# Decoder kernel on one core: the transposes of the softmax probabilities, their evictions and the weighing of the values, taken in another order

## The chip, the cores and the metric

The kernel runs on one core of a Trainium2 chip (TensorE for matmuls and transposes, VectorE, ScalarE, GpSimd, and SyncE for most DMA issues). The metric is device time in microseconds (us) of one execution; the median of several runs counts. The lines and records below name the engines PE (TensorE matmul), PEld (TensorE weight load), DVE (VectorE), ACT (ScalarE), POOL (GpSimd) and SP (SyncE).

## The reference

One decoder layer on x of 4 batches x 512 tokens x 512 features, with a layer norm after each of three parts: an RWKV mixer (a scan over time), an adjacency gate made from a second input (a top-k of similarities, a sigmoid, symmetrised), and an attention block with a mixture of experts. Nothing but the attention matters here. It has 16 heads of 128 features per batch:

```python
q = q * cos + _rotate_half(q) * sin
k = k * cos + _rotate_half(k) * sin
scores = jnp.einsum('bhqd,bhkd->bhqk', q, k) / math.sqrt(HD)
scores = jnp.where(causal[None, None], scores, jnp.finfo(jnp.float32).min)
probs = jax.nn.softmax(scores.astype(jnp.float32), axis=-1).astype(q.dtype)
out = jnp.einsum('bhqk,bhkd->bhqd', probs, v)
```

The mask is causal, so of the 512 x 512 probabilities only ten of the sixteen 128 x 128 blocks are computed.

## The kernel before

The stages follow each other: mixer products and scans first (to about 265 us), then for each of the four batches the attention (16 heads in 4 groups of 4) and the experts. The next batch's mixer scans and its top-k search ("search", "decide" on VectorE, "count" on ScalarE) are woven into a batch's attention by hand: every engine has its own program, written in the order in which it is to run, and the programs meet only through semaphores. Batch 3, the last, has nothing woven in.

A group of four heads runs on TensorE as follows (lines 1533 to 1568). It projects queries and keys of head 0 and 1 (`project_qk`, products of three matmuls each). Then, for each head hh: `scores` (line 1466, plus the causal mask by line 1468); something that fills the time in which the softmax is made (hh = 0: the values of the whole group; hh = 1 and 2: queries and keys of head hh + 1; hh = 3: the output projection of the heads that are finished); `transpose_probs`; `weigh_values`. After head 3 come the rest of the output projection (two token tiles of head 2, then head 3, lines 1564 and 1568), which waits for head 3's weighed values to be evicted, and VectorE's adding of the result (line 1245), which frees the banks for the next group's first projections.

The softmax of a head: VectorE takes row maxima (`maxima`, line 996), ScalarE exponentiates (`exps`, line 783), VectorE normalises (`normalise`, line 1004; semaphore s_Pn when all four query tiles are done). `Pr[t]` holds the probabilities of query tile t against key blocks 0 to t.

`transpose_probs` (lines 1480 to 1490) makes ten 128 x 128 transposes into three PSUM banks. Key block 0 has four query tiles and goes to bank SA, block 1 has three and goes to bank SB, block 3 has one and goes to SB's last quarter, block 2 has two and goes to the first half of bank SC. In the kernel before they go SA, SB, SC, and the semaphore s_T counts one per bank. ScalarE evicts them in `pt_out` (lines 785 to 792) with four copies: 512 columns (line 787), 384 (789), 128 (790) and 256 (792), and s_PT counts three. `weigh_values` (lines 1492 to 1500) multiplies the value block j with `PT[j]` into columns j x 128 to 512 of bank PV, accumulating over j in the order 0, 1, 3, 2, each after its count of s_PT. A float32 matmul is two matmul records in the trace, so a head has eight records at line 1498.

What stands around it on ScalarE: ahead of `pt_out` comes `swapped` for head hh + 1 when hh is 1 or 2 (lines 772 and 774, waits for the projection that TensorE made just before the transposes), the values' evictions when hh is 0 (line 869; in batches 0 to 2 an exponential of the mixer, line 708, stands between the third and the fourth of them), or only counts or nothing when hh is 3. Behind it come counts, and `ot_out` (lines 797 and 799), which evicts PV and lets GpSimd make the low part (line 572). SyncE and GpSimd have no instruction in the part changed.

The next head's `scores` wait for VectorE's rotated queries and keys (s_rope, line 980), which come from `swapped`, GpSimd's product with the sines (line 556) and VectorE.

Of the kernel before, what the change touches and what calls it, by code (L numbers as in the profile page):

```python
# [25 lines left out]
P = 128  # L26
B, T, D = 4, 512, 512
C = D // P
TC = T // P
# [119 lines left out]
def decoder(nc, dram, out):  # L149
# [5 lines left out]
    with ExitStack() as ctx:  # L155
        def sb(name, shape, dt=F32, stack=ctx):
            return stack.enter_context(nc.sbuf_tensor(name, shape, dt))

        def sem(name):
            return ctx.enter_context(nc.semaphore(name))  # L160
# [4 lines left out]
        ident = sb("ident", [P, P])  # L165
# [37 lines left out]
        PrPT = sb("PrPT", [P, 20 * P])  # L203
# [19 lines left out]
        fo = xn  # L223
        tx = PrPT[:, 0:TC * D].rearrange("p (t d) -> p t d", t=TC)
        Pr = [PrPT[:, P * (t * (t + 1) // 2):P * ((t + 1) * (t + 2) // 2)] for t in range(TC)]
        PT = [PrPT[:, P * o:P * (o + TC - j)] for j, o in enumerate((10, 14, 17, 19))]
        cmp_ = rc[:, 1, 0:3 * TC * E * E].rearrange("p (a t e j) -> p a t e j", a=3, t=TC, e=E)
        combT = rc[0:E, 0, :]

# [22 lines left out]
        ps = ctx.enter_context(nc.psum_tensor("ps", [P, 8, 512], F32))  # L252
        PJ, SA, SB, SC, PV = 0, 4, 5, 6, 7
# [74 lines left out]
        s_T = sem("T")  # L328
        s_PT = sem("PT")
        s_PV = sem("PV")  # L330
# [317 lines left out]
        def _(act):  # L648
# [135 lines left out]

            def pt_out(n):
                act.wait_ge(s_T, 3 * n + 1)
                nc.scalar.copy(PT[0], ps[:, SA, :]).then_inc(s_PT, 1)  # L787
                act.wait_ge(s_T, 3 * n + 2)
                nc.scalar.copy(PT[1], ps[:, SB, 0:3 * P])
                nc.scalar.copy(PT[3], ps[:, SB, 3 * P:T]).then_inc(s_PT, 1)  # L790
                act.wait_ge(s_T, 3 * n + 3)
                nc.scalar.copy(PT[2], ps[:, SC, 0:2 * P]).then_inc(s_PT, 1)

            def ot_out(n, g, hh):
                act.wait_ge(s_Os, n + 1)
# [47 lines left out]
            for b in range(B):  # L843
                more = b + 1 < B
                for g in range(NG):
# [13 lines left out]
                    for hh in range(GH):  # L859
                        n = 4 * G + hh  # L860
                        exps(n)
                        if f"scored{hh}" in at:
                            count(b + 1)
                        if hh == 3 and "again" in at:
                            count(b + 1)
                        if hh == 0:
                            for t in range(TC):
                                act.wait_ge(s_V, 4 * G + 4 + t + 1)
                                nc.scalar.copy(Vg[:, t, :], ps[:, PJ + t, :]).then_inc(s_Ve, 1)
                                if more and t == 2:  # L870
                                    exponentials(4 * b + 4 + g)
                        if 1 <= hh < 3:
                            swapped(G, g, hh + 1, 0)
                            swapped(G, g, hh + 1, 1)
                        pt_out(n)
                        if b == 0 and n0 + hh - 1 not in AHEAD:
                            weight_hi(n0 + hh - 1)
                        if f"weighed{hh}" in at:
                            count(b + 1)
                        ot_out(n, g, hh)  # L880
# [486 lines left out]
        def _(pe):  # L1367
            mm = nc.tensor.matmul
            tr = nc.tensor.transpose
# [47 lines left out]
            def product(dst, terms, first=True, last=True):  # L1417

                for j, (ah, al, bh, bl) in enumerate(terms):
                    start, stop = first and j == 0, last and j == len(terms) - 1  # L1420
                    mm(dst, ah, bh, start=start, stop=False, skip_group_check=True)  # L1421
                    mm(dst, ah, bl, start=False, stop=False, skip_group_check=True)  # L1422
                    ins = mm(dst, al, bh, start=False, stop=stop, skip_group_check=True)  # L1423
                return ins
# [54 lines left out]

            def transpose_probs(n):  # L1480
                pe.wait_ge(s_Pn, n + 1)
                for t in range(TC):
                    ins = tr(ps[:, SA, t * P:(t + 1) * P], Pr[t][:, 0:P], ident[:, :])
                ins.then_inc(s_T, 1)
                for t in range(1, TC):
                    tr(ps[:, SB, (t - 1) * P:t * P], Pr[t][:, P:2 * P], ident[:, :])
                tr(ps[:, SB, 3 * P:T], Pr[3][:, 3 * P:T], ident[:, :]).then_inc(s_T, 1)
                for t in range(2, TC):
                    ins = tr(ps[:, SC, (t - 2) * P:(t - 1) * P], Pr[t][:, 2 * P:3 * P], ident[:, :])
                ins.then_inc(s_T, 1)  # L1490

            def weigh_values(G, n, hh):
                if hh == 0:
                    pe.wait_ge(s_Ve, 4 * G + 4)
                pe.wait_ge(s_OT, n + 1)
                for i, j in enumerate((0, 1, 3, 2)):
                    pe.wait_ge(s_PT, 3 * n + (1, 2, 2, 3)[i])
                    ins = mm(ps[:, PV, j * P:T], Vg[:, j, hh * P:(hh + 1) * P], PT[j], start=(i == 0),  # L1498
                             stop=(i == 3), skip_group_check=True)
                ins.then_inc(s_PV, 1)  # L1500
# [35 lines left out]
            for b in range(B):  # L1536
                more = b + 1 < B
                for g in range(NG):
# [3 lines left out]
                    for hh in range(GH):  # L1542
                        n = 4 * G + hh
                        scores(n, hh)
                        if hh == 0:
                            values(b, g)
                        elif hh < 3:
                            project_qk(b, g, hh + 1)
                        else:
                            ready(b, g, 3)  # L1550
                            pe.wait_ge(s_rope, 8 * G + 10)
                            pe.wait_ge(s_Os, n + 1)
                            project_out((0, 1), range(TC))
                            pe.wait_ge(s_Os, n + 2)
                            project_out((2,), (0, 1))
                        transpose_probs(n)
                        weigh_values(G, n, hh)
# [18 lines left out]
                for k in range(C):  # L1576
                    pe.wait_ge(s_xs, 8 * b + k + 5)
                    ins = product(ps[0:E, SA, :], [(wgh[:, k, :], wgl[:, k, :], xh[:, k, :], xl[:, k, :])],
                                  first=k == 0, last=k == C - 1)
# [41 lines left out]
                for t in range(TC):  # L1621
                    ins = tr(ps[:, SC, t * E:(t + 1) * E], combT[:, t * P:(t + 1) * P], ident[0:E, 0:E])
# [5 lines left out]
                for e in range(1, E):  # L1628
                    if e == 1:
                        expert_in(1, range(2))  # L1630
                        pe.wait_ge(s_ye, 20 * b + 6)
                        for t in range(TC):
                            ins = tr(ps[0:E, SB, t * P:(t + 1) * P], lg[:, 5, t, :], ident[:, :])
# [84 lines left out]
```

## Time and profile before

| | |
|---|---|
| median of 3 runs | 1919.38 us (1912.27 to 1921.51) |
| the profiled execution | 1917.31 us, its span 1915.5 us |
| PE busy | 1783.2 us (93%) |
| DVE busy | 1331.5 us (70%) |
| ACT busy | 979.0 us (51%) |
| POOL busy | 690.2 us (36%) |
| TensorE's granted clock, mean | 0.983 of full |

Busy shares are means over stages. "Idle before" of a group of instructions is the time in which the engine had nothing running just ahead of them, with what released them. Ends of matmuls are modelled: a transpose of 128 columns is shown as 0.27 us long although the next one starts 0.11 us later, so that an idle time of PE is counted from a modelled end.

### The profile page before, as it was taken

What the parts mean: (1) busy time and instruction counts of PE and PEld (TensorE: products, weight loads), DVE (VectorE), ACT (ScalarE), POOL (GpSimd) and SP (SyncE); (2) the same over time, 40 slices, a digit from 0 to 9 for tenths busy, and PEclk for the clock granted to TensorE, in tenths of its full rate; (3) what the DMA queues carried; (4) which work ended last, traced back from release to release, by engine and by line L of the source; (5) the groups of instructions that cost most, each with busy time, mean ns of one, the idle gap of its engine ahead of it and who ended that gap; (6) DMA issues with size and microseconds to landing.
All of it is one profiled execution on the core that took longest, in us unless ns stands there. A gap on an engine that the chain in (4) does not pass through costs nothing.

```text
span 1915.5 us, 22124 instructions
## 1 busy us (share of the span) xinstructions
PE 1783.2 (93%) x7392; PEld 1281.7 (67%) x7392; DVE 1331.5 (70%) x2654; ACT 979.0 (51%) x2022; POOL 690.2 (36%) x468
## 2 busy tenths in 40 slices
PE   8987988898989899999999999999999999999798
PEld 3433466676756676777767876777767877777576
DVE  6998887878776669878776598877865353434422
ACT  5656365666654446656643455655642344444222
POOL 3667333535463423323322223423412222222122
PEclk9998999999999899999999999999999999999999
DMA  7767544154374644233254533323344442332341
GB/s 293 280 216 278 203 155 174 72 182 170 111 297 152 238 163 163 97 148 141 96 220 154 214 111 148 132 105 148 131 167 148 171 154 89 132 132 88 132 145 53
DMA packets 38417, 306.69 MB, mean 160 GB/s; under 512 B 4624, under 2 KB 5008, under 8 KB 20640
## 3 DMA queue, kind: packets, MB, share of 16 engines
q1 hardware_dynamic: 35712, 286.36, 39.9%
q10 hardware_dynamic: 2592, 18.93, 2.8%
q8 instruction: 58, 0.95, 0.2%
q14 instruction: 55, 0.45, 0.1%
HBM read 230.82 MB, written 74.45 MB: 159 GB/s over the span
## 4 chain that ended last, share of the span: by engine, by line
PE 60%; DVE 17%; ACT 7%; DVEq 7%; POOL 5%; issue 3%; DMA 1%; ACTq 0%; POOLq 0%; SPq 0%
PE ps L1421 12%; PE ps L1423 12%; PE ps L1422 12%; PE ps L1466 7%; PE ps L1498 5%; POOL sh L556 2%; DVEq L112 2%; PE ps L1413 2%; PE ps L1402 2%; DVE qk L980 2%; DVE m L109 2%; PE ps L1564 2%; DVE PrPT L1004 2%; DVE wkv L1094 1%; DVEq L110 1%
## 5 line engine op out<-in xcount | busy, mean ns | idle before, releaser
L1421 PE MATMUL ps<-xh,w 128*128 128x512 f32 x768 | 304.7, 397 | 6.0 <-ACT rc L888 2.7
L556 POOL TENSOR_TENSOR sh<-sh,rope 128x512 f32<-128x512 f32 x128 | 185.6, 1451 | 324.2 <-ACT sh L774 271.3
L1423 PE MATMUL ps<-xh,w 128*128 128x512 f32 x768 | 300.2, 391 | 0.0
L1422 PE MATMUL ps<-xl,w 128*128 128x512 f32 x768 | 300.0, 391 | 0.0
L783 ACT ACTIVATE PrPT<-ps,nmax 128x128 f32<-128x128 f32 (+3 forms) x256 | 132.5, 526 | 134.2 <-DVE nmax L996 133.3
L735 ACT ACTIVATE signs<-tk,cand,sgn 128x512 bf16<-128x512 f32 x186 | 150.6, 816 | 81.0 <-DVE cand L1035 62.3
L1421 PE MATMUL ps<-w,oh 128*128 128x512 f32 x448 | 181.5, 405 | 6.1 <-POOL ol L577 3.7
L1498 PE MATMUL ps<-PrPT,Vg 128*128 128x512 f32 (+3 forms) x512 | 159.6, 456 | 27.2 <-ACT PrPT L787 24.1
L1466 PE MATMUL ps<-qk 128*128 128x128 f32 (+3 forms) x512 | 172.4, 457 | 13.4 <-DVE qk L980 13.4
L572 POOL TENSOR_TENSOR ol<-of,oh 128x512 fp32r<-128x512 f32 x64 | 83.0, 1296 | 274.7 <-ACT oh L799 274.7
L1421 PEld LDWEIGHTS ps<-xh,w 128*128 128x128 f32 x768 | 144.5, 188 | 50.6 <-issue 9.9
L1422 PE MATMUL ps<-w,oh 128*128 128x512 f32 x448 | 175.9, 393 | 0.0
L1423 PE MATMUL ps<-w,ol 128*128 128x512 f32 x448 | 175.8, 392 | 0.0
L772 ACT ACTIVATE sh<-ps,vec 64x512 f32<-64x512 f32 x128 | 87.8, 686 | 162.9 <-PE ps L1423 162.4
L577 POOL TENSOR_TENSOR ol<-of,oh 128x512 fp32r<-128x512 f32 x64 | 82.2, 1286 | 234.8 <-ACT oh L905 234.7
L1423 PEld LDWEIGHTS ps<-xh,w 128*128 128x128 f32 x768 | 144.5, 188 | 31.1
L1422 PEld LDWEIGHTS ps<-xl,w 128*128 128x128 f32 x768 | 144.6, 188 | 28.3
L996 DVE TENSOR_REDUCE nmax<-ps 128x1 f32<-128x128 f32 (+3 forms) x256 | 113.5, 484 | 68.4 <-PE ps L1468 64.2
L1498 PEld LDWEIGHTS ps<-PrPT,Vg 128*128 128x128 f32 x512 | 84.9, 196 | 91.3 <-issue 50.5
L109 DVE MAX8 m<-tk 128x8 f32<-128x512 f32 x200 | 137.4, 687 | 6.7 <-ACT simst L684 1.5
L111 DVE MATCH_REPLACE8 tk<-m,tk 128x512 f32<-128x512 f32 x200 | 135.2, 676 | 0.3 <-issue 0.3
L980 DVE TENSOR_TENSOR qk<-rc,sh 128x512 f32<-128x512 f32 x128 | 102.3, 800 | 42.8 <-POOL sh L556 39.5
(198 smaller groups left out, 3666.9 us busy)
## 6 DMA issues: line engine op xcount, KB each, us to landing
w<-w_scratch SPq DMA_DIRECT2D x78, 2048.0 KB, 8.0
w_scratch<-w SPq DMA_DIRECT2D x18, 2048.0 KB, 10.4
ws<-in_wset SPq DMA_DIRECT2D x36, 512.0 KB, 5.8
kvr_scratch<-h SPq DMA_DIRECT2D x48, 256.0 KB, 5.7
w_scratch<-w ACTq DMA_DIRECT2D x6, 2048.0 KB, 12.2
wkv<-kvr_scratch SPq DMA_DIRECT2D x16, 768.0 KB, 4.5
qk<-in_wset ACTq DMA_DIRECT2D x10, 512.0 KB, 6.1
sim_scratch<-simst SPq DMA_DIRECT2D x4, 1024.0 KB, 9.2
```

The lines of the kernel that those rows point to most:

```text
L109: v.max(m8[:, t, :], tk[:, t, :])
L111: v.match_replace(tk[:, t, :], m8[:, t, :], tk[:, t, :], NEG)
L556: tt(sh[:, a, :], sh[:, a, :], rope[:, 1, :], ALU.mult).then_inc(s_rs, 1)
L735: ins = A(signs[:, t - 2, :], tk[:, t, :], ACT.Sign, bias=cand[:, t:t + 1].bitcast(F32), scale=sgn[:, t:t + 1], accum_out=cnt[:, t:t + 1])
L783: A(Pr[t], s_tile(t), ACT.Exp, bias=nmax[:, t:t + 1], accum_out=rsum[:, t:t + 1]).then_inc(s_P, 1)
L980: v.tensor_tensor(qk[:, hh % 2, a, :], rc[:, a, :], sh[:, a, :], ALU.add).then_inc(s_rope, 1)
L996: v.tensor_reduce(nmax[:, t:t + 1], s_tile(t), AX.X, ALU.max, negate=True).then_inc(s_nm, 1)
L1421: mm(dst, ah, bh, start=start, stop=False, skip_group_check=True)
L1422: mm(dst, ah, bl, start=False, stop=False, skip_group_check=True)
L1423: ins = mm(dst, al, bh, start=False, stop=stop, skip_group_check=True)
L1466: mm(dst, q[:, t * P:(t + 1) * P], k[:, 0:(t + 1) * P], start=True, stop=False, skip_group_check=True)
L1498: ins = mm(ps[:, PV, j * P:T], Vg[:, j, hh * P:(hh + 1) * P], PT[j], start=(i == 0), stop=(i == 3), skip_group_check=True)
```

## The change

The ten transposes go in the order SC, SB, SA instead of SA, SB, SC. ScalarE evicts in the same new order. Key blocks 1 and 3, which fill bank SB together, are evicted by one copy of 512 columns instead of two of 384 and 128; for that, block 3 now lies right behind block 1 in SBUF: blocks 0, 1, 3, 2 start at 10, 14, 17 and 18 times 128 columns, and `PT13` is the 512 columns of blocks 1 and 3. The values are weighed in the order of key blocks 2, 1, 3, 0, so that the first matmul (start) writes 256 columns of bank PV and the last one 512, where before the first wrote 512 and the last 256. The semaphores keep their numbers: three counts of s_T and three of s_PT per head.

```diff
-        PT = [PrPT[:, P * o:P * (o + TC - j)] for j, o in enumerate((10, 14, 17, 19))]
+        PT = [PrPT[:, P * o:P * (o + TC - j)] for j, o in enumerate((10, 14, 18, 17))]
+        PT13 = PrPT[:, P * 14:P * 18]
...
             def pt_out(n):
                 act.wait_ge(s_T, 3 * n + 1)
+                nc.scalar.copy(PT[2], ps[:, SC, 0:2 * P]).then_inc(s_PT, 1)
+                act.wait_ge(s_T, 3 * n + 2)
+                nc.scalar.copy(PT13, ps[:, SB, :]).then_inc(s_PT, 1)
+                act.wait_ge(s_T, 3 * n + 3)
                 nc.scalar.copy(PT[0], ps[:, SA, :]).then_inc(s_PT, 1)
-                act.wait_ge(s_T, 3 * n + 2)
-                nc.scalar.copy(PT[1], ps[:, SB, 0:3 * P])
-                nc.scalar.copy(PT[3], ps[:, SB, 3 * P:T]).then_inc(s_PT, 1)
-                act.wait_ge(s_T, 3 * n + 3)
-                nc.scalar.copy(PT[2], ps[:, SC, 0:2 * P]).then_inc(s_PT, 1)
...
             def transpose_probs(n):
                 pe.wait_ge(s_Pn, n + 1)
-                for t in range(TC):
-                    ins = tr(ps[:, SA, t * P:(t + 1) * P], Pr[t][:, 0:P], ident[:, :])
+                for t in range(2, TC):
+                    ins = tr(ps[:, SC, (t - 2) * P:(t - 1) * P], Pr[t][:, 2 * P:3 * P], ident[:, :])
                 ins.then_inc(s_T, 1)
                 for t in range(1, TC):
                     tr(ps[:, SB, (t - 1) * P:t * P], Pr[t][:, P:2 * P], ident[:, :])
                 tr(ps[:, SB, 3 * P:T], Pr[3][:, 3 * P:T], ident[:, :]).then_inc(s_T, 1)
-                for t in range(2, TC):
-                    ins = tr(ps[:, SC, (t - 2) * P:(t - 1) * P], Pr[t][:, 2 * P:3 * P], ident[:, :])
+                for t in range(TC):
+                    ins = tr(ps[:, SA, t * P:(t + 1) * P], Pr[t][:, 0:P], ident[:, :])
                 ins.then_inc(s_T, 1)
...
-                for i, j in enumerate((0, 1, 3, 2)):
+                for i, j in enumerate((2, 1, 3, 0)):
                     pe.wait_ge(s_PT, 3 * n + (1, 2, 2, 3)[i])
```

## Rows read from the trace of the kernel before

**Rows 1.** The page: part 1, busy times; part 4, the chain by engine.
```profile
PE 1783.2 (93%) x7392; PEld 1281.7 (67%) x7392; DVE 1331.5 (70%) x2654; ACT 979.0 (51%) x2022; POOL 690.2 (36%) x468
...
PE 60%; DVE 17%; ACT 7%; DVEq 7%; POOL 5%; issue 3%; DMA 1%; ACTq 0%; POOLq 0%; SPq 0%
```

**Rows 2.** The waits: waiting engine and line, releaser: us in total, times, longest.
```profile
PE ps L1498 <- ACT PrPT L787: 24.1, 35, 2.8
...
PE ps L1483 <- DVE PrPT L1004: 22.5, 22, 3.1
...
PE ps L1466 <- DVE qk L980: 13.4, 23, 1.3
```

**Rows 3.** Instructions on tile PrPT: count, duration in ns (min/median/max), first and last start.
```profile
L787 ACT COPY PrPT<-ps x64: 561/586/647, 272.1 to 1789.7; 128x512 f32<-128x512 f32 x64
L789 ACT COPY PrPT<-ps x64: 470/485/551, 272.6 to 1790.1; 128x384 f32<-128x384 f32 x64
L790 ACT COPY PrPT<-ps x64: 267/283/349, 273.0 to 1790.5; 128x128 f32<-128x128 f32 x64
L792 ACT COPY PrPT<-ps x64: 383/403/465, 273.1 to 1790.7; 128x256 f32<-128x256 f32 x64
```

**Rows 4.** Timeline: start, duration, record [idle before]; batch 3, a head hh = 1.
```profile
1553.80 0.60 PE L1483 MATMUL ps<-ident,PrPT 128*128 128x128 f32 x4
...
1554.71 0.59 ACT L787 COPY PrPT<-ps 128x512 f32<-128x512 f32 x1
1555.19 0.48 ACT L789 COPY PrPT<-ps 128x384 f32<-128x384 f32 x1
1555.44 2.40 PE L1498 MATMUL ps<-PrPT,Vg 128*128 128x512 f32 x8 [0.39 <-ACT PrPT L787]
1555.56 0.28 ACT L790 COPY PrPT<-ps 128x128 f32<-128x128 f32 x1
1555.72 0.40 ACT L792 COPY PrPT<-ps 128x256 f32<-128x256 f32 x1
```

**Rows 5.** Timeline; batch 3, the head hh = 3 of the same group.
```profile
1579.05 0.60 PE L1483 MATMUL ps<-ident,PrPT 128*128 128x128 f32 x4
...
1579.69 0.59 ACT L787 COPY PrPT<-ps 128x512 f32<-128x512 f32 x1 [5.29 <-PE ps L1483]
...
1580.42 2.40 PE L1498 MATMUL ps<-PrPT,Vg 128*128 128x512 f32 x8
...
1582.91 0.69 ACT L797 ACTIVATE of<-ps,vec 128x512 f32<-128x512 f32 x1 [1.81 <-PE ps L1498]
...
1584.34 2.11 PE L1564 MATMUL ps<-w,oh 128*128 128x512 f32 x8 [0.17 <-ACT oh L799]
```

**Rows 6.** Timeline; batch 3, the head hh = 0 of the same group.
```profile
1542.27 0.59 ACT L869 COPY Vg<-ps 128x512 f32<-128x512 f32 x1 [2.13 <-PE ps L1423]
...
1542.75 0.59 ACT L787 COPY PrPT<-ps 128x512 f32<-128x512 f32 x1
...
1543.48 2.40 PE L1498 MATMUL ps<-PrPT,Vg 128*128 128x512 f32 x8 [0.16 <-ACT PrPT L787]
```

**Rows 7.** Timeline of PE; batch 1, from a head hh = 1 to the next.
```profile
880.81 2.40 PE L1498 MATMUL ps<-PrPT,Vg 128*128 128x512 f32 x8 [0.38 <-ACT PrPT L787]
883.80 0.38 PE L1466 MATMUL ps<-qk 128*128 128x128 f32 x1 [0.59 <-DVE qk L980]
...
892.92 0.66 PE L1483 MATMUL ps<-ident,PrPT 128*128 128x128 f32 x4 [0.77 <-DVE PrPT L1004]
```

**Rows 8.** Timeline of PE; batch 0, heads hh = 3 of the second and the fourth group.
```profile
398.80 3.96 PE L1498 MATMUL ps<-PrPT,Vg 128*128 128x512 f32 x8 [2.31 <-ACT PrPT L787]
...
559.27 2.40 PE L1498 MATMUL ps<-PrPT,Vg 128*128 128x512 f32 x8 [2.19 <-ACT PrPT L787]
```

**Rows 9.** Windows: from:to, length, PE busy (x), granted clock, DMA share, GB/s; same two heads.
```profile
398.80:401.80 3.00, 3.00 (x4) 0.50 0.27 106
559.30:561.60 2.30, 2.30 (x9) 1.00 1.02 420
```

## The prediction, made before the changed kernel was run

> **What bounds the kernel now.** I read the busy shares first, then the chain of waits, then the list of waits, and last the timeline of single heads. TensorE is busy 93% of the span, and the chain that ended last runs 60% on it, 17% on VectorE and 7% on ScalarE [rows 1]. So time is to be had where TensorE stands still in the attention. The reader is to see three such places in the list of waits [rows 2]: the weighing of the values waits for the first eviction (24.1 us in 35 waits), the transposes wait for the normalised probabilities (22.5 us), and the scores wait for the rotated queries and keys (13.4 us). The change works on the first alone. What it gains there is kept only where neither of the other two follows before the gain has reached something TensorE-bound; else it is handed to that wait.
>
> **How a head runs, and when the weighing can start.** In a head hh = 1 of batch 3 [rows 4] the copy of 512 columns starts at 1554.71 and takes 0.59, and the first weighing matmul starts at 1555.44: 0.14 us from the end of a copy to the matmul that waits for it. The eight records then run through in 2.40, so nothing but the start of the first decides their end. The copies overlap a little: 0.48 us from the start of the 512-wide one to the next, that is 0.11 less than its length. A transpose starts every 0.11 us (four are shown in 0.60, one in 0.27).
>
> The change replaces the first copy of 512 columns (586 ns median) by one of 256 (403 ns) [rows 3]. Where ScalarE starts it at the same moment as before, because it was busy till then, the weighing starts 0.586 - 0.403 = 0.18 us earlier. Where ScalarE was free and waited for the transposes, it also starts after two of them rather than four.
>
> **What could take this back inside the head.** The second matmul needs the merged copy. It starts 0.40 - 0.11 = 0.29 us after the first copy and lands at 0.29 + 0.59 + 0.14 = 1.02 us; TensorE has finished block 2 at 0.40 + 0.14 + 0.48 (256 of 1280 columns of 2.40) = 1.02. That just fits: a loss of 0 to 0.02. The third copy lands at 0.29 + 0.48 + 0.59 + 0.14 = 1.50, TensorE wants it at 1.02 + 0.96 (512 of 1280 columns) = 1.98, so it has 0.48 to spare although it is now the wide one. The trace of before shows no matmul inside a head that waits for an eviction: what such a wait costs beyond the 0.14 counted already I bound by 0 and by one more such hand-over, 0.14, and half of the 0.11 at which transposes with their weight loads follow each other, so 0 to 0.2 per wait; I take 0.02, since arrival and demand are even.
>
> The ScalarE copies themselves: before 0.48 + 0.37 + 0.16 + 0.40 (starts in [rows 4]), after 0.29 + 0.48 + 0.59. Both end within 0.05 us of each other, so nothing behind `pt_out` on ScalarE (counts, `ot_out`) is later. No transpose, no matmul, no column is added or taken: TensorE's own work is the same, and SyncE's and GpSimd's programs are untouched. The moved semaphore counts are all waited for by the same instructions in line, so no instruction waits for one that is queued behind it.
>
> **The sum, by kind of head.** There are 64 heads, 16 of each kind, 4 of each in a batch.
>
> hh = 3: in batches 1 to 3 ScalarE is free (it waited 5.29 us) and TensorE starts weighing 1.37 us after its first transpose [rows 5]. After the change the second transpose is shown to end at 0.11 + 0.27 = 0.38, the copy follows 0.04 later as in the row, and would let the matmul start at 0.42 + 0.40 + 0.14 = 0.96. TensorE itself is not through its ten transposes before 10 x 0.11 = 1.10; so it starts at 1.10, 0.27 earlier. The merged copy: six transposes, 5 x 0.11 + 0.27 + 0.04 = 0.86, plus 0.59 + 0.14 = 1.59, against 1.10 + 0.48 = 1.58. I take 0.25. Behind it stands a chain with no slack: eviction of the weighed values (starts at 1582.91), its cast, and TensorE waiting 0.17 us for it at 1584.34. So all of it is kept: 12 heads x 0.25 = 3.0 us. In batch 0 ScalarE comes late here (TensorE waits 2.2 to 2.3 us [rows 8], 2.8 in the longest), so only the shorter copy counts: 4 x 0.18 = 0.7 us.
>
> hh = 0: the last eviction of the values stands ahead on ScalarE, which starts the next copy 0.48 behind it [rows 6]; the transposes of SC are ready by then, so this start does not move, and the gain is 0.18. The scores of head 1 follow with queries and keys made long ago. 16 x 0.18 = 2.9 us, kept.
>
> hh = 1 and 2: in all batches ScalarE is either busy with `swapped` or starts at once, a gain of 0.18 to 0.27 in the head. In batches 0 to 2 the next scores wait for VectorE anyway (0.59 us in [rows 7], 1.3 in the longest of [rows 2]), and what they wait for began with the projection ahead of the transposes, not with the weighing. So 24 of these 32 heads give nothing. In batch 3 nothing is woven in, no such wait is in the trace, and 8 x 0.18 = 1.5 us are kept.
>
> Together 3.0 + 0.7 + 2.9 + 1.5 = 8.1 us. The profiled execution took 1917.31 us (span 1915.5 and 1.8 around it), which is 2.1 below the median of 1919.38; the sum brings it to 1909.2, and the median to 1911.3, 0.42% less.
>
> A rule weighed against the row: the Trainium skill's page "ScalarE: Activation LUTs" (section "Step-by-step: what each stage is for") says that ScalarE takes 0.833 ns per element and lane whatever the function. By it 256 columns less would be 0.21 us rather than the 0.18 of the rows, and the 28 heads (16 + 4 + 8 above) in which only the copy's length counts would give 0.8 us more in all. The measured copies decide here.
>
> **Rivals.**
>
> Absorbed: in batches 0 to 2 the gains of hh = 0 are handed to VectorE as well. For it: in those batches VectorE carries the search, and after head 0's weighing the next transposes wait for the probabilities in many groups (0.77 us in [rows 7] is such a wait, one head later). Against it: the probabilities of head 1 come from scores that would themselves be earlier. If it holds, 12 x 0.18 = 2.2 us go, and with the half of hh = 3 of batches 1 and 2 (8 x 0.25 / 2 = 1.0) the median comes to 1914.5.
>
> Clock: in batch 0 TensorE waits 2.31 us ahead of the weighing of one hh = 3 head and then runs it at a granted clock of 0.50, which is 1.2 GHz, in 3.96 us for what elsewhere takes 2.40; in another it waits 2.19 and runs at 1.00, which is 2.4 GHz [rows 8, 9]. The change cuts these waits by 0.18. Three of the four hh = 3 heads of batch 0 are slow like that. If two of them stay at full clock, 2 x 1.56 = 3.1 us more are gained, if three 4.7: medians of 1908.2 and 1906.6. Against it: two single rows are no law, and the fall may come elsewhere as easily. The Trainium skill's page "TensorE: Matmul & The Clock Gate" (section "HAM oscillation — how this bites in real kernels") says that a wait between matmul groups can re-throttle the array, so that the next group starts cold; the trace agrees in these heads, and shows the full clock behind waits of 0.1 to 0.4 us.
>
> The other side, a second and a third wait: the merged copy is on the edge (1.02 against 1.02). The point from which it decides is the merged copy landing 0.18 us later than TensorE's demand; from there the new wait eats what the shorter first copy gave. A hand-over from ScalarE to a weight load within a running group of matmuls that costs 0.2 us, twice in each head, would make 0.4 - 0.2 = 0.2 us of loss in each of the 40 heads that count: +8 us, 1927.4. Against it: the second hand-over has 0.48 us to spare, so it would need a price of its own that no row shows.
>
> No effect: ScalarE is not where I think at the moment of the first copy, TensorE's ten transposes and the chain of weight loads set the start, and nothing moves: 1919.4. Rows 4 and 6 speak against it, as TensorE visibly waits there for the copy.
>
> **How the numbers follow.** Forecast (1911.3): 0.45. Absorbed (1914.5): 0.2. Clock (about 1907): 0.17. Second wait (1927): 0.08. No effect (1919): 0.1. About 0.5% (9.6 us) is what a measurement of this kernel can tell from no change; the forecast lies just inside it. Faster by more than that: 0.4 of the forecast's cases, 0.9 of the clock's, a tenth of the absorbed ones, together 0.35. Slower by more: most of the second wait and what a drift of the median adds, 0.09. The rest, 0.56, is within 0.5%. The range from 1903 to 1921 takes in the clock's gain at its largest with the spread of the runs below it, and no effect above it; the second wait and a part of the tails are left out.
>
> **What would show it.** In a batch 3 head hh = 1 the first weighing matmul should start 0.2 us after the last transpose's modelled end instead of 0.39, in hh = 0 and hh = 3 without any idle time; the idle time of TensorE ahead of the weighing should fall from 24.1 us to about 18, most of it left in batch 0. Inside the eight records there should be no gap: their 2.40 should stay. In batches 1 and 2 the wait of the scores for VectorE after hh = 1 should grow by just what the weighing gains (0.59 to about 0.8). It would be wrong if the eight records take 2.5 or more (the merged copy late), or if TensorE's waits for VectorE grow after hh = 0 too.

## The result, and the profile after

The changed kernel takes 1907.36 us (median of 6 runs, 1904.35 to 1909.74) against 1918.81 us (1912.27 to 1921.51, 6 runs) beside it: a ratio of 0.9945, 95% interval 0.9928 to 0.9962. That is 11.5 us less by the medians and 0.55% by the ratio, where 8.1 us (0.42%) and 1911.3 were forecast. The interval of the ratio is 7.3 to 13.8 us, so the forecast gain lies in it as well. The profiled execution took 1904.6 us.

The page of the changed kernel: parts 1 and 4, and its group of the weighing from part 5.

```profile
PE 1777.0 (93%) x7392; PEld 1274.8 (67%) x7392; DVE 1331.6 (70%) x2654; ACT 976.2 (51%) x1958; POOL 691.4 (36%) x468
...
PE 59%; DVE 17%; ACT 7%; DVEq 7%; POOL 5%; issue 3%; DMA 2%; ACTq 1%; POOLq 0%; SPq 0%
...
L1498 PE MATMUL ps<-PrPT,Vg 128*128 128x256 f32 (+3 forms) x512 | 156.1, 449 | 16.9 <-ACT PrPT L788 16.9
```

Against [rows 1], PE has the same number of records, and ACT has 64 records fewer. PE's busy time is 6 us less, but 5 us of this are a matter of counting: the weighing now starts before the modelled end of the last transpose, and over the 64 heads the two overlap by 5.3 us where they overlapped by 0.2. TensorE's mean granted clock is 0.983 in both profiled executions. The list of waits of the changed kernel, to be read beside [rows 2]:

```profile
PE ps L1483 <- DVE PrPT L1004: 23.1, 22, 3.1
...
PE ps L1466 <- DVE qk L980: 19.3, 23, 1.6
...
PE ps L1498 <- ACT PrPT L788: 16.9, 25, 2.4
```

The weighing waits 7.2 us less (24.1 to 16.9), and the scores 5.9 us more for VectorE (13.4 to 19.3): where heads hh = 1 and 2 of batches 0 to 2 gained, the next wait took it. These idle times count from modelled ends and so do not add up to the gain; the starts do. These are the same three kinds of head in batch 3 as in [rows 4, 5, 6], from the timeline of the changed kernel: hh = 0, then hh = 1, then hh = 3. The first line stands ahead of [rows 6] in the kernel before: the transposes of its head hh = 0.

```profile
1542.07 0.60 PE L1483 MATMUL ps<-ident,PrPT 128*128 128x128 f32 x4
```

```profile
1533.55 0.38 PE L1483 MATMUL ps<-ident,PrPT 128*128 128x128 f32 x2
...
1534.22 0.38 ACT L788 COPY PrPT<-ps 128x256 f32<-128x256 f32 x1
...
1534.75 2.40 PE L1498 MATMUL ps<-PrPT,Vg 128*128 128x256 f32 x8
...
1545.09 0.38 PE L1483 MATMUL ps<-ident,PrPT 128*128 128x128 f32 x2
...
1546.00 0.37 ACT L788 COPY PrPT<-ps 128x256 f32<-128x256 f32 x1
1546.27 0.59 ACT L790 COPY PrPT<-ps 128x512 f32<-128x512 f32 x1
1546.52 2.40 PE L1498 MATMUL ps<-PrPT,Vg 128*128 128x256 f32 x8 [0.17 <-ACT PrPT L788]
1546.75 0.60 ACT L792 COPY PrPT<-ps 128x512 f32<-128x512 f32 x1
...
1570.05 0.38 PE L1483 MATMUL ps<-ident,PrPT 128*128 128x128 f32 x2
...
1570.47 0.37 ACT L788 COPY PrPT<-ps 128x256 f32<-128x256 f32 x1 [4.92 <-PE ps L1483]
...
1571.14 2.40 PE L1498 MATMUL ps<-PrPT,Vg 128*128 128x256 f32 x8
```

In hh = 1 the weighing starts 1.43 us after the first transpose instead of 1.64, in hh = 3 1.09 instead of 1.37, in hh = 0 1.20 instead of 1.41 (1543.48 - 1542.07). The eight records still take 2.40, without a gap: the merged copy is in time. The first copy starts at the same distance as before in hh = 1 (0.91) and earlier in hh = 3 (0.42 instead of 0.64).

The profiled pair differs by 12.9 us in its spans (1915.5 and 1902.6), and not all of that is the change. From the first transposes of a batch's first head to those of its last, the batches 0 to 3 take 4.0, 1.7, 1.6 and 2.7 us less. The rest, 2.9 us, lies ahead of, between and behind these stretches, and there the times swing both ways: from the last transposes of batch 1 to the first of batch 2 it is 154.90 us before and 151.24 after, from batch 2 to batch 3 149.76 and 152.70. The granted clock of these windows swings with them (0.97 against 1.00, behind the busy time and the count of PE). The kernel before:

```profile
1000.00:1130.00 130.00, 126.46 (x546) 0.97 0.41 152
...
1400.00:1535.00 135.00, 132.27 (x572) 1.00 0.40 147
```

and the changed kernel:

```profile
1000.00:1130.00 130.00, 125.93 (x569) 1.00 0.46 167
...
1400.00:1535.00 135.00, 132.27 (x580) 0.97 0.35 126
```

Only the last head hh = 3 of each batch, some 0.27 us, carries the change into these stages. A single pair of executions can so be off by some 3 us for reasons that have nothing to do with the order, and the stretches inside the attention are the better measure of it.

### The profile page after: what moved, and what is told of

It is laid out like the page before. It is cut to its first block, busy times and chain, and to the rows that moved or that the text cites. A ratio compares the mean times of both kernels' runs of the same rounds, so it can differ in the third digit from the quotient of the medians.

```text
span 1902.6 us, 22060 instructions
## 1 busy us (share of the span) xinstructions
PE 1777.0 (93%) x7392; PEld 1274.8 (67%) x7392; DVE 1331.6 (70%) x2654; ACT 976.2 (51%) x1958; POOL 691.4 (36%) x468
## 4 chain that ended last, share of the span: by engine, by line
PE 59%; DVE 17%; ACT 7%; DVEq 7%; POOL 5%; issue 3%; DMA 2%; ACTq 1%; POOLq 0%; SPq 0%
PE ps L1421 13%; PE ps L1423 12%; PE ps L1422 12%; PE ps L1466 7%; PE ps L1498 4%; POOL sh L557 3%; PE ps L1402 3%; DVEq L112 2%; PE ps L1413 2%; DVE qk L980 2%; DVE m L109 2%; PE ps L1564 2%; DVE PrPT L1004 2%; ACT signs L736 1%; DVE wkv L1094 1%
## 5 line engine op out<-in xcount | busy, mean ns | idle before, releaser
L1466 PE MATMUL ps<-qk 128*128 128x128 f32 (+3 forms) x512 | 172.6, 457 | 19.3 <-DVE qk L980 19.3
L1498 PE MATMUL ps<-PrPT,Vg 128*128 128x256 f32 (+3 forms) x512 | 156.1, 449 | 16.9 <-ACT PrPT L788 16.9
L973 DVE SCALAR_TENSOR_TENSOR rc<-ps,vec,rope 128x512 f32<-128x512 f32 x128 | 95.5, 746 | 39.6 <-ACT sh L775 39.6
```

The lines of the kernel that those rows point to most:

```text
L1466: mm(dst, q[:, t * P:(t + 1) * P], k[:, 0:(t + 1) * P], start=True, stop=False, skip_group_check=True)
```

## The experiments

Ratios are to the kernel before on the same chip, with their 95% intervals. The runs of the first two groups of kernels were made in two sittings, in which the kernel before had medians of 1917.84 and 1917.28 us.

**The order alone, and the merging alone.** Only the order (e1), with the copy of bank SB split as before:

```diff
-                nc.scalar.copy(PT13, ps[:, SB, :]).then_inc(s_PT, 1)
+                nc.scalar.copy(PT[1], ps[:, SB, 0:3 * P])
+                nc.scalar.copy(PT[3], ps[:, SB, 3 * P:T]).then_inc(s_PT, 1)
```

> The new order of transposes, evictions and matmuls, but blocks 1 and 3 evicted by two copies (384, then 128) as in the kernel before. Theory A (the short first copy and its early transposes make the gain, the merging only keeps the second matmul from waiting): first weighing matmul as early as in the changed kernel (1.42 us after the first transpose where ScalarE is busy, 1.09 where it is free), but the second block's data lands 0.29 + 0.37 + 0.28 + 0.14 = 1.08 us after the first copy's start against a demand at about 1.00 to 1.02, so a gap of 0.05 to 0.1 us inside the eight records; in 40 heads that count 2 to 4 us slower than the changed kernel, about 1910. Rival B (the merging is worth half or more): 1913 to 1915, gaps of 0.2 us.

Measured: 1908.66 us, ratio 0.9945 (0.9925 to 0.9966). Only the merging (e2), in the order of the kernel before and with block 3 right behind block 1 in SBUF:

```diff
                 act.wait_ge(s_T, 3 * n + 2)
-                nc.scalar.copy(PT[1], ps[:, SB, 0:3 * P])
-                nc.scalar.copy(PT[3], ps[:, SB, 3 * P:T]).then_inc(s_PT, 1)
+                nc.scalar.copy(PT13, ps[:, SB, :]).then_inc(s_PT, 1)
```

> The order of the kernel before (SA, SB, SC; weighed 0, 1, 3, 2), with the one merged copy of SB. Theory A: the weighing waits only for the first copy, which stays 512 wide, so the first matmul stays at 1.64 and 1.36 us after the first transpose and the time stays within 1 us of the kernel before (1918 to 1919). Rival B: one instruction less on ScalarE per head is worth something by itself: 3 us or more faster.

Measured: 1918.18 us, ratio 1.0001 (0.9988 to 1.0013). The weighing in both, in the timeline of a batch 3 head hh = 1; first the kernel with the order alone:

```profile
1551.05 2.45 PE L1499 MATMUL ps<-PrPT,Vg 128*128 128x256 f32 x8 [0.17 <-ACT PrPT L788]
```

and the kernel with the merging alone:

```profile
1554.92 2.40 PE L1498 MATMUL ps<-PrPT,Vg 128*128 128x512 f32 x8 [0.38 <-ACT PrPT L788]
```

The order moves the start of the weighing (idle time 0.17 instead of 0.38), the merging does not. The split copies lengthen the eight records by 0.05 to 0.06 (2.45), as expected; that is 2.3 us in 40 heads, too little for these intervals to show. So the gain is the order's, and the merging by itself is worth nothing that was measured. Theory A holds.

**The merged copy made late (e5).** An idle ScalarE copy ahead of the merged one:

```diff
                 act.wait_ge(s_T, 3 * n + 2)
+                nc.scalar.copy(ps[:, SC, 2 * P:T], ps[:, SB, 0:2 * P])
                 nc.scalar.copy(PT13, ps[:, SB, :]).then_inc(s_PT, 1)
```

> The changed kernel with one more ScalarE copy (256 columns, SB to the unused half of SC, read by nobody) between the first and the merged copy, so that the merged one starts 0.26 us later, 0.26 past TensorE's demand. Theory A (a late merged copy costs just its lateness): a gap of 0.25 to 0.3 us inside the eight records (first to last 2.05 to 2.1 us instead of 1.80), so the whole gain of the first copy is eaten where ScalarE is busy (heads hh = 0, and hh = 1 and 2 of batch 3) and most of it where it is free: 7 to 10 us slower than the changed kernel, about 1916. Rival (the prediction's second-wait price, 0.2 us for each hand-over inside a running group on top of the lateness): gap of 0.45 and more, 1925.

Measured: 1916.13 us, ratio 1.0000 (0.9987 to 1.0013), 8.9 us above the changed kernel run beside it (1907.19). From its timeline, a batch 3 head hh = 1:

```profile
1550.51 0.37 ACT L788 COPY PrPT<-ps 128x256 f32<-128x256 f32 x1
1550.78 0.38 ACT L790 COPY ps<-ps 128x256 f32<-128x256 f32 x1
1551.03 2.69 PE L1499 MATMUL ps<-PrPT,Vg 128*128 128x256 f32 x8 [0.17 <-ACT PrPT L788]
1551.09 0.59 ACT L791 COPY PrPT<-ps 128x512 f32<-128x512 f32 x1
```

The start is as in the changed kernel, the eight records take 2.69 instead of 2.40. The merged copy starts 0.58 after the first instead of 0.27, 0.31 later, and costs 0.29. A wait inside a running group of matmuls thus costs its lateness and nothing on top. This prices the rival on the other side: the whole gain can be lost to it, but it needs the copy to be late; the hand-over of 0.2 us that the prediction put in its range is not there.

**The parts of the kernel (e3, e4).** The change in batch 0 alone:

```diff
             def pt_out(n):
+                if n < 16:
...
+                else:
...
```

(and likewise the transposes and the order of the weighing; for the other kernel the condition is n >= 16).

> The change in the 16 heads of batch 0 alone, the other 48 as in the kernel before. Theory C (in batch 0 the shorter waits keep TensorE at 2.4 GHz in the second and third group's head hh = 3): 2 x 1.6 us from the clock and 4 x 0.2 from the shorter copy, hh = 0 handed to VectorE: 3.5 to 4.5 us faster, about 1914.5 to 1915.5, and in the profile the eight records of both heads in 2.4 us. Rival D (the clock in these heads is chance, it falls in some executions of either kernel): under 1.5 us faster, and one of the two heads or another one slow in the profile.

Measured: 1915.3 us, ratio 0.9983 (0.9968 to 0.9997), that is 3.3 us with an interval of 0.6 to 6.1, which holds the numbers of theory C and of rival D. In its profile both heads in question take 2.40.

> The change in the 48 heads of batches 1 to 3 alone. Both theories: batch 0 unchanged with its slow heads; hh = 3: 12 x 0.27, hh = 0: 12 x 0.20, hh = 1 and 2 of batch 3: 8 x 0.16, together 3.2 + 2.4 + 1.3 = 6.9 us faster, about 1912. Theory C: this and the batch 0 kernel's gain add up to the whole (11.5 us); rival D: they miss it by 3 us or so, which would then be drift of the clock elsewhere.

Measured: 1908.57 us, ratio 0.9952 (0.9933 to 0.9971), that is 9.2 us with an interval of 5.6 to 12.8. The 6.9 us lie inside, the point is above them. In the trace the changed batches 1 to 3 are 1.5, 1.7 and 3.2 us shorter between their first and last transposes (255.62, 257.03 and 243.77 against 257.13, 258.75 and 246.96), 6.4 us, and the last heads hh = 3 add some 0.8: 7.2 us by the trace, close to what was expected. The two parts add up to 12.5 us in their ratios, and the whole is 10.6: they are additive within what these runs can tell. Whether batch 0's part came from the clock is not decided by the time; that needed the next pair.

**TensorE kept busy where it stands still (e6, e9).** Matmuls into PV, overwritten by the weighing, in the changed kernel (e6) and in the kernel before (e9):

```diff
             def transpose_probs(n):
+                if n == 14:
+                    pe.wait_ge(s_OT, n + 1)
+                    for _ in range(3):
+                        mm(ps[:, PV, :], ident[:, :], rope[:, 0, :], start=True, stop=True)
                 pe.wait_ge(s_Pn, n + 1)
...
                 pe.wait_ge(s_OT, n + 1)
+                if n in (3, 7, 11, 15):
+                    for _ in range(2):
+                        mm(ps[:, PV, :], ident[:, :], rope[:, 0, :], start=True, stop=True)
```

> The changed kernel with matmuls whose result is overwritten put where TensorE would stand still longest in batch 0: two of 512 columns before the weighing in the four heads hh = 3, three before the transposes of the last group's head hh = 2. Theory C (the clock falls to 1.2 GHz only because TensorE stands still there): the eight records take 2.2 us in all of these heads, also in the first group's (about 4.0 in the changed kernel), 2 to 3 us faster than the changed kernel, about 1905. Rival D (the fall has another cause): no difference, or slower by the added 1.7 us where they don't fit.

Measured: 1904.45 us (1903.49 to 1905.94), ratio 0.9938 (0.9924 to 0.9953).

> The same filling in the kernel before. Theory C: the heads that ran at 1.2 GHz (3.96 to 4.48 us for eight records) take 2.40, so 2 + 1.6 + 1.6 = 5 us faster, about 1913. Rival D: no difference. If theory C holds, what the change gained by the clock in batch 0 (3.3 us in its profile) is shown to be no property of the new order itself.

Measured: 1912.99 us, ratio 0.9978 (0.9968 to 0.9989). And the changed kernel once more:

> The changed kernel once more, unedited, for its time beside the other runs on this chip and a second profile. Both theories: 1906 to 1909. Theory C: in the second and third group's head hh = 3 of batch 0 the eight records take 2.2 us again. Rival D: one of them is slow in this profile.

Measured: 1907.19 us, ratio 0.9951 (0.9935 to 0.9966). The weighing in heads hh = 3 of batch 0's first three groups, from the timeline of the kernel before with filling, to be read beside [rows 8]; ahead of it the same heads of the first and third group in the kernel before:

```profile
319.23 4.48 PE L1498 MATMUL ps<-PrPT,Vg 128*128 128x512 f32 x8 [2.84 <-ACT PrPT L787]
...
477.20 4.01 PE L1498 MATMUL ps<-PrPT,Vg 128*128 128x512 f32 x8 [2.31 <-ACT PrPT L787]
```

With filling:

```profile
317.61 2.43 PE L1505 MATMUL ps<-PrPT,Vg 128*128 128x512 f32 x8 [1.03 <-ACT PrPT L787]
...
395.05 2.43 PE L1505 MATMUL ps<-PrPT,Vg 128*128 128x512 f32 x8 [0.51 <-ACT PrPT L787]
...
471.85 2.43 PE L1505 MATMUL ps<-PrPT,Vg 128*128 128x512 f32 x8 [0.51 <-ACT PrPT L787]
```

All three run in 2.43 instead of 4.48 (first group), 3.96 and 4.01, at a granted clock of 1.00 (2.4 GHz) where it had been 0.50 (1.2 GHz): the fall came with TensorE's standing still, and theory C holds for this. The expected 5 us came out as 4.2 (interval 2.1 to 6.1). In the changed kernel the filling gives 2.5 us by the ratios, as expected, but the intervals of the two ratios overlap. This is the fastest kernel with the whole computation.

The filling does not take every fall out of batch 0. In the first group of the changed kernel the filling matmuls themselves met the lower clock, at a granted 0.50 from 315.2 to 318.6, and took 3.44 us where they take 1.88 in the kernel before, so that the weighing began 4.56 us after the first transpose instead of 3.94:

```profile
315.44 3.44 PE L1502 MATMUL ps<-rope,ident 128*128 128x512 f32 x4
```

In the kernel before with filling the clock fell at 540.5, in the last group's scores, after a wait of 2.39 us for VectorE, and that cost 1.5 us.

The pair says what the change is worth with the falls in the heads hh = 3 gone or nearly so: 0.9978 to 0.9938, 7.7 us, or 8.5 by the medians. The unfilled pair of the same sitting gives 9.4 by the ratio and 10.1 by the medians. The difference, 1 to 2 us, points to the clock's share, but each of these numbers is uncertain by some 3 us, and the share is chance in each execution. The same two heads (second and third group) in the changed kernel and in its second profile; first the changed kernel:

```profile
398.37 2.40 PE L1498 MATMUL ps<-PrPT,Vg 128*128 128x256 f32 x8 [2.11 <-ACT PrPT L788]
...
475.06 2.40 PE L1498 MATMUL ps<-PrPT,Vg 128*128 128x256 f32 x8 [2.10 <-ACT PrPT L788]
```

and the same kernel again:

```profile
395.23 2.40 PE L1498 MATMUL ps<-PrPT,Vg 128*128 128x256 f32 x8 [2.10 <-ACT PrPT L788]
...
471.90 3.44 PE L1498 MATMUL ps<-PrPT,Vg 128*128 128x256 f32 x8 [2.10 <-ACT PrPT L788]
```

After the same wait of 2.10 the records take once 2.40 and once 3.44. So the sign that was set down for rival D, one of the two heads slow, came too: standing still makes the fall possible, and it does not come each time. All unfilled profiles, these two heads each: with the weighing of the kernel before, 3.96 and 4.01; 4.02 and 4.05 (e4); 3.64 and 2.40 (e2); 2.40 and 2.40 (e10, below). With the new order, 2.40 and 2.40; 2.40 and 3.44; 2.40 and 2.40 (e3); 3.42 and 2.44 (e1); 2.69 and 4.05 (e5, of which 0.29 are its late copy); 2.40 and 2.40 (e11, below). The clock fell in 5 of 8 heads with the old order and in 3 of 12 with the new. That points to the shorter wait making it rarer, but a fourth-group head of e1 fell too after a wait of 1.96 (4.08 us), and the numbers are too few: that the change itself moves the clock is not shown.

**Why hh = 0 gave nothing in batch 0 (e10, e11).** The prediction kept 0.18 us of each hh = 0 head in all batches. In batch 0 it is not there: from the transposes of hh = 0 to those of hh = 1 in the second group the kernel before takes 366.71 - 352.90 = 13.81 us, the changed one 366.48 - 352.70 = 13.78. Timeline of the kernel before, VectorE and GpSimd and the transposes:

```profile
357.83 5.67 POOL L566 TENSOR_TENSOR w<-ws,w 128x1024 fp32r<-128x1024 f32 x2
...
362.85 2.05 DVE L1004 TENSOR_SCALAR PrPT<-PrPT,rinv 128x128 f32<-128x128 f32 x2
363.45 1.30 POOL L572 TENSOR_TENSOR ol<-of,oh 128x512 fp32r<-128x512 f32 x1
...
364.70 1.35 POOL L556 TENSOR_TENSOR sh<-sh,rope 128x512 f32<-128x512 f32 x1
...
365.05 1.60 DVE L1004 TENSOR_SCALAR PrPT<-PrPT,rinv 128x384 f32<-128x384 f32 x2
...
366.71 0.55 PE L1483 MATMUL ps<-ident,PrPT 128*128 128x128 f32 x3 [0.81 <-DVE PrPT L1004]
```

and of the changed kernel:

```profile
357.61 5.66 POOL L567 TENSOR_TENSOR w<-ws,w 128x1024 fp32r<-128x1024 f32 x2
...
362.40 2.27 DVE L1004 TENSOR_SCALAR PrPT<-PrPT,rinv 128x128 f32<-128x128 f32 x2
363.22 1.30 POOL L573 TENSOR_TENSOR ol<-of,oh 128x512 fp32r<-128x512 f32 x1
...
364.48 1.34 POOL L557 TENSOR_TENSOR sh<-sh,rope 128x512 f32<-128x512 f32 x1
...
364.82 1.60 DVE L1004 TENSOR_SCALAR PrPT<-PrPT,rinv 128x384 f32<-128x384 f32 x2
...
366.48 0.44 PE L1483 MATMUL ps<-ident,PrPT 128*128 128x128 f32 x2 [1.03 <-DVE PrPT L1004]
```

The transposes of hh = 0 are 0.20 earlier in the changed kernel. VectorE starts the normalisation 0.45 us earlier, so 0.25 more than that, but takes 2.27 instead of 2.05 and loses it again; elsewhere the same two instructions take 0.55. GpSimd's subtraction for the weights (L566) starts and ends 0.22 earlier, as the group as a whole. Record by record, VectorE's first three normalisations end at 363.58, 364.90 and 366.26 in the kernel before, each 0.08 to 0.21 behind the end of one GpSimd instruction: the subtraction for the weights, the one for the low part (L572) and the product with the sines (L556). In the changed kernel the distances are the same. The suspicion: VectorE stands behind GpSimd, instruction by instruction, and the long subtraction makes GpSimd late enough for that. So GpSimd's two subtractions were replaced by fills with zeros:

```diff
                     pool.wait_ge(s_wh, 2 * m + hf + 1)
+                    if short:
+                        nc.gpsimd.memset(wl[:, slot, 2 * hf:2 * hf + 2, :].rearrange("p c n -> p (c n)").bitcast(F32), 0.0).then_inc(s_split, 1)
+                        continue
...
-                        weight_lo(n0 - 1)
+                        weight_lo(n0 - 1, short=True)
```

> The kernel before, but in head hh = 0 of each group of batch 0 GpSimd fills the low part of one weight matrix with zeros (two fills of 1024 columns) rather than computing it (two subtractions, 5.7 us), so a part of the weights' low halves is left out. Theory E (in batch 0 the normalisation of head hh = 1 on VectorE stands behind GpSimd's long subtraction, and the transposes behind it): the first two normalisations of hh = 1 take about 0.55 us instead of 2.05, the transposes' wait of 0.81 us goes or shrinks, and the way from the transposes of hh = 0 to those of hh = 1 (13.81 us in the second group) gets 0.8 us or more shorter. Rival F (VectorE's own queue of search steps is the bound): the two normalisations and the wait stay. Time: 0 to 4 us faster.

Measured: 1910.1 us, ratio 0.9967 (0.9953 to 0.9982).

> The changed kernel with the same zeros in place of the same low parts. Theory E: here the gain of hh = 0 is no longer taken back: the way from the transposes of hh = 0 to those of hh = 1 is 0.15 to 0.21 us shorter than in the kernel before with the same zeros, where between the two kernels with the full subtraction it differs by 0.03. Rival F: it differs by 0.03 here too.

Measured: 1900.69 us, ratio 0.9918 (0.9899 to 0.9937); the kernel before had 1917.78 beside both. From the kernel before with the zeros:

```profile
350.93 0.49 PE L1486 MATMUL ps<-ident,PrPT 128*128 128x128 f32 x3
...
355.85 1.83 POOL L567 MEMSET w<- 128x1024 f32 x2
...
360.88 0.55 DVE L1007 TENSOR_SCALAR PrPT<-PrPT,rinv 128x128 f32<-128x128 f32 x2
...
363.80 0.38 PE L1486 MATMUL ps<-ident,PrPT 128*128 128x128 f32 x2
```

and from the changed kernel with the zeros:

```profile
351.02 0.38 PE L1486 MATMUL ps<-ident,PrPT 128*128 128x128 f32 x2
...
363.66 0.38 PE L1486 MATMUL ps<-ident,PrPT 128*128 128x128 f32 x2
```

The normalisation takes 0.55, no wait stands ahead of the transposes, and the way is 12.87 us before and 12.64 after: 0.23 shorter, where it was 0.03. In all four groups it is 0.19 to 0.23. GpSimd's low part (L575 in this kernel) has now ended at 358.9, before the normalisation starts, and its product with the sines comes after it, so the three instructions that stood in the way are gone together; which of them counts how much is not separated. Theory E holds in this wider sense. The Trainium skill's page "SBUF — State Buffer" (section "Who interferes with whom") says that VectorE and GpSimd share a pair of ports, that a `tensor_scalar` can run in a mode that uses it, and that whoever issues first then holds the pair for the whole instruction while the other is fully blocked. The trace agrees, with 2.05 and 2.27 us in place of 0.55 and ends that follow GpSimd's one by one; in which mode VectorE ran no run here shows.

## Why the prediction was right or wrong, step by step

- What bounds: right. The gain is an earlier start of the weighing, and heads hh = 1 and 2 of batches 0 to 2 hand it to VectorE. Timeline of the changed kernel, the scores after the batch 1 head of [rows 7], whose wait of 0.59 has become 0.81:

```profile
878.16 0.49 PE L1466 MATMUL ps<-qk 128*128 128x128 f32 x2 [0.81 <-DVE qk L980]
```

- The shorter first copy, 0.18 us: right in mechanism, undersized. In batches 1 to 3 the weighing starts 0.21 to 0.22 earlier in every head where ScalarE was busy before, since a copy of 256 columns takes 373 ns (median) as the first of the three, not the 403 it took as the last of four:

```profile
L788 ACT COPY PrPT<-ps x64: 348/373/432, 272.6 to 1778.2; 128x256 f32<-128x256 f32 x64
```

- hh = 3, 0.25 us: the weighing starts 0.27 to 0.28 earlier, and the way to the next group's transposes is 0.25 to 0.30 shorter in eight of nine groups of batches 1 to 3. In the ninth, from the second to the third group of batch 3, it is 0.03: TensorE waits 0.42 us instead of 0.14 for the eviction of the weighed values. This is not the order's doing: e2, with the order of before, has such a wait there too (0.45), and e1 and e4, with the new order, have none. The cause stays open. The limit by TensorE's own transposes, 1.10, is 1.09. Right.
- hh = 3 in batch 0, 0.18: too much. The clock hides it in most profiles, but between e10 and e11 both heads in question, of the second and the third group, ran in 2.40. The weighing starts 0.22 earlier there, and the next group's transposes only 0.09 and 0.13. Behind the copies ScalarE has two casts of weights (2.0 us) ahead of the eviction of the weighed values, and so TensorE waits 0.27 instead of 0.14 for that eviction.
- The merged copy on the edge, a loss of 0 to 0.02: right; 2.40 stayed. With 0.31 us more it costs 0.29 (e5).
- hh = 1 and 2 in batch 3, 0.18: the scores start 0.21 earlier, but the next transposes 0.14 to 0.18 (11.94 us from [rows 4]'s first record to the next head's before, 11.80 after). This is no loss that the order brings: between the filled kernels, and between e10 and e11, the same ways are 0.18 to 0.22 shorter.
- hh = 0 in batch 0, 0.18 kept: wrong. It was 0.03. The step that failed is "kept" for all 16 heads: the rival "absorbed" holds for batch 0 and not for batches 1 and 2, and its reason was not the search on VectorE but VectorE's standing behind GpSimd, which the weight subtraction makes late in these heads, and which happens in batch 0 alone. The step costs 0.7 us of the 8.1.
- hh = 1 and 2 in batches 0 to 2, nothing: right but for one head. In batch 0's first group the way after hh = 2 is 0.28 us shorter.
- The sum, 8.1 us: e9 against e6 gives 7.7 to 8.5. Stretch by stretch it can be seen more sharply. From its first to its last transposes, batch 1 is 1.7 us shorter, batch 2 1.6 and batch 3 2.7 (3.2 in the filled pair), where the prediction's terms give 1.5, 1.5 and 2.9 for the same stretches. Some 0.6 too much for batch 0 and about as much too little for the shorter first copy and hh = 3 offset each other: that the sum is so close is in part luck.
- What the forecast left out and a rival carried: the clock. The measured 1907.4 is the number of the clock rival (1908.2), not of the forecast (1911.3). In the profiled execution both heads in question did run at 2.4 GHz (3.2 us). But by the repeated profiles this is a matter of chance in each execution, worth 1 to 2 us in the medians as far as the filled pair can tell, and the swings between the batches, of 3 us and either sign, are as large. The rival's number fits, and its mechanism, that the shorter wait keeps the clock up, is not shown.
- The Trainium skill's page "ScalarE: Activation LUTs" (section "Step-by-step: what each stage is for") gives 0.833 ns per element, by which 256 columns fewer would be 0.21 us. The trace agrees: the measured copies of one kernel, 587 and 373 ns, differ by 0.21. The row with 403 ns on which the prediction went was the worse guide here. A copy of 256 columns took 392 ns as the last of three in e2 and 366 as the second, from PSUM to PSUM, in e5, so its surroundings move it; what in them does is not shown.

## What to carry to other kernels

Where one engine evicts several tiles and another consumes them in order, let the smallest go first: its shorter copy and the fewer producers ahead of it start the consumer, and the larger ones are hidden behind it as long as each lands before it is wanted; here being late cost just the lateness. Before counting such a gain, follow it to the next wait of the consumer, and look there not only at the queue of the engine waited for but at what else can hold it, here the instructions of GpSimd beside it. Where a stall has to stay, matmuls that nobody reads can keep TensorE's clock up. They gave 4.2 us in the kernel before and about 2.5 on top of the change, and in one of the filled places they met the lower clock themselves and made the weighing 0.6 us late. And before a time of this size is put down to an edit, compare the stretches that the edit touches, and not the whole spans alone.

## What the runs showed of the hardware that was not expected

- The clock after the same stall is not the same in each execution: after a wait of 2.10 us ahead of the weighing 2.40 and 3.44 us for the same eight records, in two profiles of one kernel.
- Two VectorE instructions of 0.55 us together took 2.05 and 2.27 beside GpSimd: the first ended 0.08 us behind a subtraction of 128 x 1024, the second 0.15 behind the next GpSimd instruction, and a third 0.21 behind the one after.
- The same ScalarE copy of 256 columns takes 373 ns (median) ahead of the others and 403 behind them (392 behind two of 512 columns in e2, and 366 for the idle one of e5, from PSUM to PSUM).
- Matmuls put in to keep the clock up took 3.44 us for four records at a granted clock of 0.50, where they take 1.88 at full clock.
